# Reciprocal roots of the first two batches from an integer seed on VectorE, with changed spins and tails, in a macaron block with routed experts

## The diff under test

The groups in which x1's arguments are made go from four of two batches to six. For the first two groups, which hold batch 0 and batch 1, DVE makes the reciprocal root alone: it shifts the argument's bits, subtracts them from a constant as integers, and does three Newton steps. The first of them is done within the loop of the first experts on DVE. ACT normalises both batches before it loads the table of Ln and Exp. The turns in which later groups, reciprocals and the normalisation for the second feed-forward are done are moved. TensorE gets further matmuls whose results nobody reads (`spin`), and the down projections' last turns are drawn together by one (`down_turns`).

```diff
+RSQRT_START = float(0x5F3759DF)
-X1_GROUPS = ((0, 2), (2, 4), (4, 6), (6, 8))
+X1_GROUPS = ((0, 1), (1, 2), (2, 3), (3, 5), (5, 7), (7, 8))
+X1_AHEAD = 2
...
+def down_turns(j):
+
+    k = max(j - DOWN_LAG, 0)
+    if j < DOWN_LAG:
+        return ()
+    if j < SLOT_TILES - 2:
+        return (k,)
+    return (k, k + 1) if j == SLOT_TILES - 2 else (k + 1,)
...
 # ACT
-            act.preload_act_table_set("natural_log_exp_and_others")
...
-            seed_x1(0)
             normalise(0)
+            normalise(1)
+            act.preload_act_table_set("natural_log_exp_and_others")
             for i in range(B + 3):
                 if 1 <= i <= B:
                     keys(i - 1)
-                if i in (1, 3, 5):
-                    seed_x1((i + 1) // 2)
                 if 1 <= i <= B:
                     one_more(i - 1)
                 if i < B:
                     xa_copy(i)
-                if i + 1 < B:
+                if i == 2:
+                    reciprocal_seed(0)
+                if i in (1, 2, 4, 6):
+                    seed_x1(X1_AHEAD + i // 2)
+                if 1 <= i and i + 1 < B:
                     normalise(i + 1)
+                elif B - 1 <= i < B + 2:
+                    normalise_ffn(i - 6)
                 if i in (5, 7, 9):
                     seed_x2((i - 5) // 2)
-                if 2 <= i < B + 2:
+                if 3 <= i < B + 2:
                     reciprocal_seed(i - 2)
...
-                if 6 <= i < B + 2:
-                    normalise_ffn(i - 6)
+                if i == 6:
+                    normalise_ffn(0)
...
 # DVE
+            def x1_estimate(k):
+
+                b0, b1 = X1_GROUPS[k]
+                t = slice(BT * b0, BT * b1)
+                val, tmp = m1["val"][:, t], m1["tmp"][:, t]
+                step.after(step.mark(v.tensor_scalar(x1_shifted[:, t], m1["arg"][:, t].bitcast(I32), 1, None, ALU.arith_shift_right)))
+                step.after(step.mark(v.tensor_scalar(val.bitcast(I32), x1_shifted[:, t], -1.0, RSQRT_START, ALU.mult, ALU.add)))
+                for _ in range(3):
+                    step.after(step.mark(v.tensor_tensor(tmp, val, val, ALU.mult)))
+                    step.after(step.mark(v.scalar_tensor_tensor(tmp, tmp, -0.5, m1["arg"][:, t], ALU.mult, ALU.mult)))
+                    step.after(step.mark(v.scalar_tensor_tensor(val, tmp, 1.5, val, ALU.add, ALU.mult)))
+                v.tensor_tensor(m1["bias"][:, t], m1["neg"][:, t], val, ALU.mult).then_inc(x1_rows_ready, 1)
...
 # DVE, experts
-                for j in range(SLOT_TILES + DOWN_LAG):
+                for j in range(SLOT_TILES + DOWN_LAG - 1):
                     if j < SLOT_TILES:
                         hidden(j)
-                    if j >= DOWN_LAG:
-                        y_sum(j - DOWN_LAG)
+                    for k in down_turns(j):
+                        y_sum(k)
...
+                    if f == 0 and j == SLOT_TILES - 1:
+                        x1_args(0)
+                        x1_estimate(0)
...
 # DVE, attention
-            x1_args(0)
-            x1_rows(0)
+            x1_args(1)
+            x1_estimate(1)
             for i in range(1, B + 3):
-                if i in (1, 3, 5):
-                    x1_args((i + 1) // 2)
+                if i in (1, 4, 6):
+                    x1_args(X1_AHEAD + i // 2)
+                if i == 1:
+                    x1_rows(X1_AHEAD)
                 if 2 <= i < B + 2:
                     scan_k(i - 2)
                     product(i - 2)
-                if i in (1, 3, 5):
-                    x1_rows((i + 1) // 2)
+                if i in (4, 6):
+                    x1_rows(X1_AHEAD + i // 2)
...
+                if i == 2:
+                    x1_args(X1_AHEAD + 1)
+                    x1_rows(X1_AHEAD + 1)
...
 # TensorE
                 mm(rank_ps[:, TILES * E:2 * TILES * E], ones_b[:, :], hot, start=True, stop=True).then_inc(ranks_ready, 1)
+                spin(ht_ps[0], 32)
                 pe.wait_ge(tok_part_ready, f + 1)
...
+                if f == 0:
+                    spin(ht_ps[1], 8)
                 pe.wait_ge(experts_ready, f + 1)
...
-                for j in range(SLOT_TILES + DOWN_LAG):
+                for j in range(SLOT_TILES + DOWN_LAG - 1):
                     if j < SLOT_TILES:
                         up(j)
-                    if j >= DOWN_LAG:
-                        down(j - DOWN_LAG)
+                    for k in down_turns(j):
+                        down(k)
...
             for b in range(B):
                 xn_transpose(0, b)
-                spin(ht_ps[0], 2)
+                spin(ht_ps[0], 3)
...
             score_batch(0, B - 1)
+            spin(ht_ps[0], 4)
             ranks(0)
```

More of the change, by code:

```diff
@@ L210, in macaron @@
         first_rows = [row_stats(f"first{g}", 1, ROW_TILES) for g in range(ROW_GROUPS)]
+        x1_shifted = sb("x1_shifted", [P, TILES], I32)
         m1 = {k: sb(f"x1_{k}", [P, TILES]) for k in ("sum", "diff", "m2", "neg", "arg", "log", "tmp", "val", "bias")}
@@ L709, in seed_x1 @@
                 t = slice(BT * b0, BT * b1)
-                act.wait_ge(x1_args_ready, k + 1)
+                act.wait_ge(x1_args_ready, k - X1_AHEAD + 1)
                 step.after(step.mark(nc.scalar.activation(m1["log"][:, t], m1["arg"][:, t], ACT.Ln)))
@@ L1070, in route, with x1_args @@
                 v.tensor_scalar(exp_i[:, :], exp_f[:, :], float(E - 1), None, ALU.min).then_inc(experts_ready, 1)
+            def x1_args(k):
+                b0, b1 = X1_GROUPS[k]
+                t = slice(BT * b0, BT * b1)
+                for b in range(b0, b1):
+                    dve.wait_ge(y_gathered[b], 16 * BT)
+                mean_a, sq_a, mean_b, sq_b = (x1[:, t, D + c] for c in (1, 2, 4, 5))
+                step.mark(v.tensor_tensor(m1["sum"][:, t], mean_a, mean_b, ALU.add))
+                step.mark(v.tensor_tensor(m1["diff"][:, t], mean_a, mean_b, ALU.subtract))
+                step.after(step.mark(v.tensor_tensor(m1["m2"][:, t], sq_a, sq_b, ALU.add)))
+                a = step.mark(v.scalar_tensor_tensor(m1["diff"][:, t], m1["diff"][:, t], 0.25, m1["diff"][:, t], ALU.mult, ALU.mult))
+                step.mark(v.tensor_scalar(m1["neg"][:, t], m1["sum"][:, t], -0.5, None, ALU.mult))
+                step.after(a)
+                step.after(step.mark(v.scalar_tensor_tensor(m1["m2"][:, t], m1["m2"][:, t], 1.0 / D, m1["diff"][:, t],
+                                                            ALU.mult, ALU.add)))
+                arg = v.tensor_scalar(m1["arg"][:, t], m1["m2"][:, t], LN_EPS, None, ALU.add)
+                if k < X1_AHEAD:
+                    step.after(step.mark(arg))
+                else:
+                    arg.then_inc(x1_args_ready, 1)
@@ new lines, in x1_rows @@
+            def x1_rows(k):
+                b0, b1 = X1_GROUPS[k]
+                t = slice(BT * b0, BT * b1)
+                val, tmp = m1["val"][:, t], m1["tmp"][:, t]
+                dve.wait_ge(x1_seeded, k - X1_AHEAD + 1)
+                step.after(step.mark(v.tensor_tensor(tmp, val, val, ALU.mult)))
+                step.after(step.mark(v.scalar_tensor_tensor(tmp, tmp, -0.5, m1["arg"][:, t], ALU.mult, ALU.mult)))
+                step.after(step.mark(v.scalar_tensor_tensor(val, tmp, 1.5, val, ALU.add, ALU.mult)))
+                v.tensor_tensor(m1["bias"][:, t], m1["neg"][:, t], val, ALU.mult).then_inc(x1_rows_ready, 1)
@@ L1114, in experts @@
                         list_late(j)
-                    if f == 0 and j >= DOWN_LAG:
-                        y_moments(j - DOWN_LAG)
+                    if f == 0:
+                        for k in down_turns(j):
+                            y_moments(k)
                     if f == 0:
                         attention_constants(j)
+                    if f == 0 and j == SLOT_TILES - 1:
+                        x1_args(0)
+                        x1_estimate(0)
             def set_up():
@@ L1208, in _ @@
             experts(0)
[L1211 to L1237, removed]
             def group(g):
```

## The program it belongs to

```python
def _rms_norm(x, scale, eps=1e-6):
    return x * (scale * jax.lax.rsqrt(jnp.mean(x ** 2, axis=-1, keepdims=True) + eps))

def _L0_ffn_ref(x, scale, centroids, up_w, down_w):
    xn = _rms_norm(x, scale)
    ids = jnp.argmin(_dist2(xn, centroids), axis=-1)
    for e in range(8):
        a, g = jnp.split(xn @ up_w[e], 2, axis=-1)
        y = (a * silu(g)) @ down_w[e]
        out = jnp.where((ids == e)[..., None], y, out)
    return out + x

def _L0_attn_ref(x, ...):
    r, k, v = jnp.split(x @ W_rkv + b_rkv, 3, axis=-1)
    r, k = sigmoid(r), exp(k)
    kv = k * v
    # u1, u2: scans y[t] = lam * y[t-1] + u[t] of kv and of k over the 512 tokens
    return ((u1 + gamma * kv) / (u2 + gamma * k + 1e-6) * r) @ W_o + b_o

x = x + 0.5 * ffn(layernorm(x))
x = x + attn(layernorm(x))
x = x + 0.5 * ffn(layernorm(x))
```

## Baseline

| | |
|---|---|
| median of 3 runs | 278.84 us (275.85 to 280.53) |
| profiled execution | 274.68 us, span 272.9 us |
| TensorE matmul busy | 243.8 us, 89% of the span |
| DVE busy | 195.0 us, 71% |
| ACT busy | 187.5 us, 69% |
| GpSimd (POOL) busy | 156.5 us, 57% |
| mean granted TensorE clock | 0.933 |

### Profiler output for the unedited kernel

One profiled execution on the slowest core, in us unless ns is written; L12 is line 12 of the kernel. 1 busy time (PEld: TensorE's weight loads), 2 busy tenths in 40 slices (PEclk: granted clock), 3 DMA queues, 4 the chain that ended last, 5 costly groups with the idle time before them and its releaser, 6 DMA issues. The chain is left out here.

```text
span 272.9 us, 5730 instructions
## 1 busy us (share of the span) xinstructions
PE 243.8 (89%) x1376; PEld 178.2 (65%) x1376; DVE 195.0 (71%) x688; ACT 187.5 (69%) x491; POOL 156.5 (57%) x181
## 2 busy tenths in 40 slices
PE   7993277999999996999999999999679999999991
PEld 3772244889999983444556556556446899999980
DVE  3988993887777773539758979899968765565650
ACT  3489504888988876885575657563833988988970
POOL 8271047777777677777300004255477777777675
PEclk9995559999999999799999999999956999999998
DMA  6899901254646645221100000011033445531100
GB/s 172 232 355 218 158 10 49 54 119 83 119 85 104 100 98 122 52 50 40 30 1 2 0 1 23 22 44 41 27 105 112 134 150 142 149 107 49 50 22 9
DMA packets 27879, 23.49 MB, mean 86 GB/s; under 512 B 4538, under 2 KB 24137, under 8 KB 27848
## 3 DMA queue, kind: packets, MB, share of 16 engines
q1 hardware_dynamic: 23304, 13.86, 19.3%
q0 software_dynamic: 4544, 9.26, 14.8%
HBM read 13.18 MB, written 10.38 MB: 86 GB/s over the span
## 5 line engine op out<-in xcount | busy, mean ns | idle before, releaser
L513 POOL DMA_INDIRECT slot_scratch<-rows_mem,pos x32 | 32.6, 1018 | 55.0 <-ACT rows_mem L762 34.5
L1085 DVE TENSOR_TENSOR hid<-up_ps,silu 128x256 f32<-128x256 f32 x78 | 33.1, 424 | 33.3 <-ACT silu L619 32.4
L502 POOL DMA_INDIRECT gathered<-xn_scratch,src_tok x39 | 38.6, 991 | 27.9 <-DVE src_tok L1066 16.3
L1490 PEld LDWEIGHTS y_ps<-down_half,ht 128*128 128x128 f32 x312 | 46.1, 190 | 7.5 <-issue 1.7
L1490 PE MATMUL y_ps<-down_half,ht 128*128 x312 | 47.8, 276 | 0.2
L611 ACT ACTIVATE xt_hi<-tr,cols 128x128 fp32r<-128x128 f32 x78 | 28.6, 368 | 25.1 <-PE tr L1454 24.9
L526 POOL DMA_INDIRECT out<-rows_mem,x_xn x36 | 35.5, 985 | 12.3 <-issue 9.8
L518 POOL DMA_INDIRECT x_xn<-y_scratch,pos_i x32 | 32.9, 1030 | 10.9 <-issue 9.5
L1463 PE MATMUL up_ps<-up_hi,xt_hi 128*128 x78 | 38.0, 487 | 0.6 <-DVE xt_lo L1076 0.6
L619 ACT ACTIVATE silu<-up_ps 128x256 f32<-128x256 f32 x78 | 30.0, 384 | 5.6 <-PE up_ps L1465 5.6
L1465 PE MATMUL up_ps<-up_hi,xt_lo 128*128 x78 | 31.0, 397 | 0.0
(11 more groups left out here) (265 smaller groups left out, 523.3 us busy)
## 6 DMA issues: line engine op xcount, KB each, us to landing
x_xn<-slot_scratch SPq DMA_DIRECT2D x39, 72.0 KB, 2.0
y_scratch<-y_out SPq DMA_DIRECT2D x13, 201.0 KB, 2.9
xn_scratch<-rows_mem SPq DMA_DIRECT2D x8, 260.0 KB, 6.4
x_xn<-in_L_attn_inputs SPq DMA_DIRECT2D x8, 256.0 KB, 4.5
up_raw<-in_L_ffn_up_w SPq DMA_DIRECT2D x1, 2048.0 KB, 9.6
slot_scratch<-empty_row SPq DMA_DIRECT2D x9, 72.0 KB, 6.3
gathered<-xn_scratch,src_tok POOLq DMA_INDIRECT x39, 2.8
out<-rows_mem,x_xn POOLq DMA_INDIRECT x36
```

Source lines behind the costliest of these rows:

```text
L502: pool.indirect_dma_start(gathered[:, j % GATHER_BUFS, :], None, xn_dram, bass.IndirectOffsetOnAxis(ap=src_tok[:, j:j + 1], axis=0)).then_ ...
L513: pool.indirect_dma_start(slot_dram, bass.IndirectOffsetOnAxis(ap=pos2[:, t:t + 1], axis=0), rows_out[:, t, :], None).then_inc(scattered[g ...
L1085: v.tensor_tensor(hid[:, n % HID_BUFS, :], up_ps[n % 2][:, 0:HID], silu[:, n % 2, :], ALU.mult).then_inc(hid_ready, 1)
L1490: last = mm(y_ps[n % 2][:, 0:D], ht[:, n % HT_BUFS, c * P:(c + 1) * P], down_half[:, at], start=c == 0, stop=c == 1)
```

## On the chip

New time over old: 1.0408, so slower.

The changed kernel takes 287.44 us (median of 4 runs, 285.89 to 287.78), the kernel before 277.42 us. The ratio is 1.0408, with a 95% interval of 1.0373 to 1.0443: slower by 4.1%. All ratios in this text are taken over fast executions alone, so they differ somewhat from the quotients of the medians beside them (1.036 here). The profiled execution took 287.59 us, with a span of 285.9 us against 272.9 us; this pair lies 13.0 us apart, somewhat more than the medians (10.0 us).

A forecast was written before the change was run, and what follows sets the result against it. TensorE works almost without a gap from about 114 us, so delaying attention's first copy was taken to delay the end. Terms: 4.7 - 1 - 0.6 - 1 = +2.1 us, giving 280.9 us, range 276 to 285.5 us (8 in 10).

The forecast's parts named there:

- slower by over 2%: Outcome for the whole kernel's time, given 18%, beside 76% for within 2% and 6% for faster by over 2%.
- The hand-over: First experts to attention: ACT copies batch 0 only after batch 1's normalisation and the table load, 4.7 us later.
- What comes back: In attention, smaller groups avoid DVE's 3.21 us wait for gathered rows; TensorE idles only 0.76 us there: about 1 us gained.
- The spins in the routing: They raise the clock ahead of 32 matmuls of 4.51 us, but DVE is busy splitting weights until then: nearly nothing.
- The shorter tails: Ends of both expert stages, with the down projections' last turns drawn together: 0.6 us gained.
- The second feed-forward's rows are normalised sooner: Rows for the second feed-forward are normalised earlier: 1 us gained.
- The table load in the hand-over: On ACT before batch 0's copy: the load takes 1.28 us, which was hidden before the change.

## Review

### Why the prediction was wrong

The prediction was 280.9 us, with 276 to 285.5 us as its range, by a sum of +2.1 us on 278.84 us, the median of three runs. Measured were 287.44 us, 4.1% more than before (3.7 to 4.4%); with a fourth run the median before is 277.42 us. The direction of the sum was right, its size was not, and slower by over 2% had been given 18%.

**The main cause.** The change moves ACT's seeds of the reciprocal roots (Ln and Exp) behind the copy of the turn's transposed batch. DVE stands in the middle of its own turn until it has the seed, and the copy waits for TensorE. In turns 4 and 6 of attention DVE was idle for 4.43 and 4.36 us, and TensorE later ran dry waiting for DVE's gate products. With the seeds alone put ahead again (turns 1, 4 and 6), the kernel took 280.15 us, a ratio of 1.0211 instead of 1.0408: 5.4 us, give or take 2, about half of the loss. The second cause is the hand-over between the first experts and attention, where ACT copies batch 0 only behind batch 1 and a table load. With the hand-over put back as well, the kernel took 275.92 us, a ratio of 1.0041: another 4.7 us, of which about 1 us may belong to the spins, which were over sooner in that execution.

Step by step:

1. The hand-over: DVE needs 3.4 us per batch, ACT goes in program order through batch 1 and the table load, and batch 0's copy starts 4.7 us later. Right in mechanism. Arguments and estimate of batch 0 took 3.4 us (104.14 to 107.51 us), those of batch 1 3.5 us (109.25 to 112.72 us). The copy came 7.2 us later, of which 3.0 us had been brought along from the routing, so its own share is 4.2 us. The trade was bad because the copy needs neither batch 1 nor the table: with the copy put first and nothing else changed, the kernel took 282.52 us, ratio 1.0287, 3.3 us less. The copy then started at 111.58 us, held by TensorE's transposes and no longer by ACT. The Trainium skill, "TensorE: Matmul & The Clock Gate", section "Architectural detail: the array is 16× 32×32, not 1× 128×128", states that ACT and DVE are strict FIFO. This trace agrees: the copy started at 115.72 us, directly behind the table load, although TensorE had finished its transposes at 111.70 us.

2. What comes back: the smaller groups avoid DVE's wait for gathered rows, so about 1 us. This is the step that failed. The wait for gathered rows did vanish (8.3 us in two waits before, none after). But the prediction took the new turns of the groups as a pure gain and did not ask, for each turn, where ACT gives the seed that DVE's refinement waits for. In its place stood 18.4 us of waits for the seed in four, 8.8 us of them in turns 4 and 6, and attention from the first keys to the last x2 copy took 92.25 us instead of 85.83: a loss of 6.4 us where the sum had a gain of 1. With the seeds ahead of the copy it took 84.49 us, and 85.39 and 85.29 us in two further kernels with that order, so 0.4 to 1.3 us less than before: about the gain that the step had expected for the groups themselves.

3. The spins in the routing change nearly nothing. The time bears it out, as far as the intervals tell: without the added spins the kernel took 286.55 us, ratio 1.0426 (1.0374 to 1.0478), against 1.0408. The reasoning was incomplete. The prediction saw that faster matmuls would not help, since DVE was busy until then; it did not see that the spins can end too late. In the profiled execution they took 9.54 us, at a granted clock of 0.58 from 24 to 32 us, and the sum was read 2.9 us later. In five further traces with the same spins the clock of that stretch was 0.61 to 1.00 and the sum was read at 39.23 to 36.93 us, sooner the higher the clock; the kernel before has 36.75. Why the clock is granted in one execution and not in another stays open.

4. The shorter tails give 0.6 us. No such gain shows in the time. With the down projections at their old distance the kernel took 286.42 us, ratio 1.0413 (1.0357 to 1.0468). The traces show a gain and a loss. One turn less means that each down projection follows its own tile's copy more closely, and in the second experts it waited 0.55 us for it, three times in a row; the last y sum came 5.96 us after the last up projection, against 4.48 before. The scatters of the output end the kernel all the same 0.5 us sooner (7.44 us from the last up projection to the last scatter, 7.96 before, and 7.94 with the old distance put back). In the first experts DVE's estimate delayed the y sums in either order; with the estimate gone, the last y sum came 5.95 us after the last up projection, against 4.48 before.

5. The second feed-forward's rows are normalised sooner, which gives 1 us. From the last x2 copy to the first up projection it is 9.23 us instead of 10.77, so 1.5 us came back, and in the six further traces with that order it is 8.69 to 9.49 us. That the earlier normalisation is what gives it was not tried alone.

By the ratios the loss of 4.1% is 11.2 us: about 5.4 us for the seeds and 4.7 us for the hand-over make 10.1 us, and the rest, 0.4% or about 1 us, is not clear of the noise.

The table load in the hand-over, which the prediction priced at 1.28 us, took 1.28 us, and from the end of the normalisation before it (114.41 us) to the copy behind it (115.72 us) passed 1.31 us. The Trainium skill, "ScalarE: Activation LUTs", section "What ACT_TABLE_LOAD costs", gives 1283 ns for the load, which this trace agrees with, and another 1380 ns of drain for every switch of sets. The drain does not show here, and the measurement decides.

### What to carry to other kernels

When a producer and a consumer both run in fixed order, moving one of them means checking every turn: what stands ahead of the producer's work, what that waits for, and what the consumer can't do meanwhile. A small operation that another engine waits for (0.21 us here) belongs ahead of anything that itself waits for a third engine (a copy behind 1.45 us of idle time); with that order changed in three turns, the kernel lost 5.4 us. Before new work is put ahead of a table load or a copy to "use idle time", ask whether the first consumer needs it; here the first copy needed neither the second batch nor the table. Matmuls that are put in only to keep the clock up can outlast the wait that they were to fill: with the 32 spins here the next sum was read 0.2 to 2.9 us later than before, from one execution to another.

### What the runs showed of the hardware

The 32 matmuls of the routing take 4.51 us at either clock, 141 ns each. That is the length of one of their weight loads (142 to 143 ns), which take the same time at either clock too. Before, in stretches with a granted clock of 0.50 (1.2 GHz), and after, where it was 1.00 (2.4 GHz) between 32 and 40 us (columns: minimum, median and maximum of one in ns, first and last start in us):

```profile
L1421 PEld LDWEIGHTS tr<-x_xn x32: 142/143/166, 32.1 to 36.3; 128*128 128x128 bf16 x32
```

```profile
L1465 PEld LDWEIGHTS tr<-x_xn x32: 142/143/148, 34.9 to 39.1; 128*128 128x128 bf16 x32
```

The operand is one of eight interleaved masks, so its elements are eight apart in memory. That this distance is the reason was not tried. The 32 matmuls have 78 columns. Matmuls of 512 columns do follow the clock: the six warm-up matmuls ahead of the first experts took 2.74 us before, at a granted clock of 0.50, and 1.47 us after, at 1.00.
